# A fourth PSUM bank for the laid-out weights of a dense position's burst

## The edit

The laid-out weights go round over four banks instead of three: 6, 7, 5 and 3. Bank 3 is also one of the two banks of the key scores. So item 1 of the burst, the first to write bank 3, waits until VectorE has picked the best keys of the first half of the scores (`picked`), and the second half of the scores, where it follows a burst, waits until all of the burst's weights have been used (`v_done`). The number of banks also sets the credit of `v_done`, and so which item may be laid out when. A call of `lay_out` in the first half of a head's step, where no item was ever placed, is dropped.

```diff
-        G_BANKS = 3
+        lay_ps = work_ps + [m.ps[:, 3, :].rearrange("p (n k) -> p n k", k=P)]
+        G_BANKS = len(lay_ps)
         S_CREDIT, ROWS_CREDIT, DIAG_CREDIT, V_CREDIT, SUM_CREDIT = 2, HEADS, 2, G_BANKS, 1
...
-            def lay_out(w, c):
+            def lay_out(w, c, q):
...
                 pe.wait_ge(v_done, w.d * (2 * ITEMS) + (2 * c + 2))
-                if c == G_BANKS // 2:
+                if c == 1:
                     pe.wait_ge(dense_read, w.d + 1)
+                    pe.wait_ge(picked, q * 2 + 2)
...
-                        last = pe.matmul(work_ps[(2 * c + side) % G_BANKS][:, i, :],
+                        last = pe.matmul(lay_ps[(2 * c + side) % G_BANKS][:, i, :],
...
-                        for c in items_at(w, 2 * at):
-                            lay_out(w, c)
...
                         for c in items_at(w, 2 * at + 1):
-                            lay_out(w, c)
+                            lay_out(w, c, preparations[0][0])
...
                         if phase == TOP_A:
+                            if items_at(w, 2 * at + 1):
+                                pe.wait_ge(v_done, w.d * (2 * ITEMS) + (2 * ITEMS + V_CREDIT))
                             score(q, 1)
...
-                    dve.tensor_tensor(values, values, work_ps[n % G_BANKS][:, 0:HOT, :].rearrange("p t b -> p b t"),
+                    dve.tensor_tensor(values, values, lay_ps[n % G_BANKS][:, 0:HOT, :].rearrange("p t b -> p b t"),
```

## The computation

```python
qh = (q_tok @ Wq.T + bq).reshape(-1, H, 2, HALF)                    # H = 8 heads
sub_scores = einsum('nhcf,hcef->nhce', qh, keys)                    # the key scores, 128 keys a side
s, idx = top_k(sub_scores, 8)
all_scores, all_idx = ...                                           # 64 pairs of a head
best_s, best_pos = top_k(all_scores, 8)
indices = take_along_axis(all_idx, best_pos)                        # 8 of 16384 experts a head
x = gelu(einsum('nd,nhkd->nhk', q_tok, w_down_embed[indices]))
out = einsum('nhk,nhkd->nd', x * softmax(best_s), w_up_embed[indices])
```

## Where the time went without the edit

| | before |
|---|---|
| median of 3 runs | 8834.55 us (8831.14 to 8836.3) |
| profiled execution, its own time | 8833.32 us |
| its span | 8831.4 us |
| mean granted TensorE clock | 0.844 |
| PE busy | 7217.1 us (82%) |
| DVE busy | 6529.7 us (74%) |
| ACT busy | 4551.6 us (52%) |
| POOL busy | 6042.7 us (68%) |
| HBM | 192 GB/s over the span |

### Its profile

The page is one execution under the profiler, slowest core; times in us unless marked ns, Lnnn a source line. Parts: engine busy times, 40 slices in busy tenths (PEclk is TensorE's granted clock), DMA queues, the critical chain, the costliest instruction groups (busy, mean ns, idle before and its releaser), DMA issues.

```text
span 8831.4 us, 200729 instructions
## 1 busy us (share of the span) xinstructions
PE 7217.1 (82%) x60401; PEld 6762.2 (77%) x60401; DVE 6529.7 (74%) x33049; ACT 4551.6 (52%) x13754; POOL 6042.7 (68%) x6332
## 2 busy tenths in 40 slices
PE   8976688888888888888888888888888888888864
PEld 8964687887877877877877877877877877877863
DVE  4568777777777777777778777778778778777863
ACT  2243465565565565565565555555555555555542
POOL 0043677777777777777777777777777777777777
PEclk9999787887887887887887887888888888888875
DMA  5522576676676676675676676666666666666753
GB/s 184 168 98 81 167 227 189 216 224 186 214 223 187 212 223 187 215 222 186 215 223 187 215 220 187 219 218 190 219 215 192 215 215 193 215 215 190 223 162 100
DMA packets 599462, 1729.82 MB, mean 196 GB/s; under 512 B 132148, under 2 KB 175800, under 8 KB 598200
## 3 DMA queue, kind: packets, MB, share of 16 engines
q1 hardware_dynamic: 251712, 876.85, 30.8%
q0 software_dynamic: 294912, 805.70, 30.2%
q10 hardware_dynamic: 51688, 33.67, 1.3%
HBM read 1678.47 MB, written 18.61 MB: 192 GB/s over the span
## 4 chain that ended last, share of the span: by engine, by line
PE 57%; DVE 15%; ACT 8%; issue 7%; POOL 3%; ACTq 0%; DVEq 0%; DMA 0%; POOLq 0%
PE ps L1189 16%; PE ps L1174 12%; PE ps L1213 12%; PE ps L1203 10%; DVE big L1379 5%; PE ps L1155 3%; POOL big L990 3%; PE ps L1145 3%; ACT scratch L1080 2%; DVE scratch L1284 2%; ACT big L1055 2%; DVE big L1400 2%; ACT scratch L1007 2%; ACT scratch L1063 2%; DVE scratch L1279 1%
## 5 line engine op out<-in xcount | busy, mean ns | idle before, releaser
L990 POOL DMA_INDIRECT big<-in_table,scratch x6144 | 5851.4, 952 | 2099.7 <-issue 1921.8
L1189 PE MATMUL ps<-scratch 64*128 64x128 f32 x11776 | 1467.5, 422 | 667.6 <-DVE big L1379 555.5
L1189 PEld LDWEIGHTS ps<-scratch 64*128 64x128 f32 x11776 | 1277.4, 312 | 853.0 <-issue 757.2
L1400 DVE CUSTOM_DVE_ANT_0 big<-big,scratch 128x128 f32<-128x128 f32 x6144 | 1370.9, 287 | 706.7 <-DMA big<-in_table,scratch 706.7
L1080 ACT ACTIVATE scratch<-ident,scratch 128x128 f32<-128x128 f32 x6144 | 1874.3, 392 | 22.7 <-PE ps L1213 11.7
L1213 PE MATMUL ps<-big,scratch 128*128 128x128 f32 x12288 | 1641.1, 291 | 145.3 <-ACT scratch L1080 124.7
L1174 PE MATMUL ps<-scratch,big 128*128 128x128 f32 x11776 | 1504.4, 282 | 248.3 <-ACT big L1055 160.8
L1213 PEld LDWEIGHTS ps<-big,scratch 128*128 128x128 f32 x12288 | 1563.0, 206 | 165.9 <-ACT scratch L1080 124.3
L1174 PEld LDWEIGHTS ps<-scratch,big 128*128 128x128 f32 x11776 | 1401.1, 195 | 320.1 <-ACT big L1055 205.5
L1063 ACT ACTIVATE scratch<-scratch 128x128 f32<-128x128 f32 x2944 | 930.0, 390 | 1063.2 <-DVE scratch L1366 1063.2
L1379 DVE TENSOR_TENSOR big<-big,ps 128x512 f32<-128x512 f32 x1472 | 946.1, 684 | 657.1 <-PE ps L1189 656.9
(11 more groups left out here) (108 smaller groups left out, 5826.7 us busy)
## 6 DMA issues: line engine op xcount, KB each, us to landing
big<-in_down_t SPq DMA_DIRECT2D x736, 512.0 KB
big<-in_up_t SPq DMA_DIRECT2D x736, 512.0 KB
big<-in_table,scratch POOLq DMA_INDIRECT x6144
big<-in_x SPq DMA_DIRECT2D x168, 448.0 KB, 3.9
scratch<-hmid ACTq DMA_DIRECT2D x188, 64.0 KB
out_h<-scratch ACTq DMA_DIRECT2D x142, 64.0 KB
big<-scratch SPq DMA_DIRECT2D x35, 256.0 KB, 2.3
scratch<-big SPq DMA_DIRECT2D x35, 256.0 KB, 2.3
```

The costliest lines, as they stand in the source:

```text
L990: pool.indirect_dma_start(out=rows[:, k, :], out_offset=None, in_=table, in_offset=bass.IndirectOffsetOnAxis(ap=experts[w.buf][:, k:k + 1] ...
L1189: last = pe.matmul(work_ps[(2 * c + side) % G_BANKS][:, i, :], hot1[c % HOT_BUFS][part, i * EXP:(i + 1) * EXP], hot2[c % HOT_BUFS][part, i ...
L1400: last = dve.tensor_tensor_reduce(row, row, xn[w.buf], 1.0, 0.0, ALU.mult, ALU.add, x[:, k:k + 1])
```

## Timing with the edit

New time over old: 0.9781, so faster.

The kernel after the change takes 8644.83 us (8643.08 to 8648.26, 4 runs) against 8835.42 us for the kernel before in the same session: ratio 0.9781, 95% interval 0.9769 to 0.9794, or 190.6 us less.

A forecast was written before the change was run, and what follows sets the result against it. The prediction took GpSimd's gathers to pace the expert stage, with at most 178 us of stall to win; some 6 us in each of 23 rounds, 138 us, gave 8697 us, between 8655 and 8785.

The forecast's parts named there:

- The period inside the burst: In each burst, VectorE runs back to back: period 2.91 to about 2.48 us, twelve periods give 5.2 us.
- The last three items: At the burst's end, without one-hots, TensorE at 2.08 us an item becomes the limit; about 2.7 us come off.
- 7.9 was forecast: Whole burst: twelve periods and the last three items together shorten it by 7.9 us.
- The waits for the key scores: At both burst sides: the later head sum costs some 2.2 us, the start nothing.
- the end-side wait: Behind the burst, second-half key scores follow the last weighing; head sum comes some 2.2 us later.
- the start-side wait: At burst start, waiting for VectorE's picks costs nothing, as they precede the weighing anyway.
- The path: Expert stage: GpSimd's gathers pace the kernel; some 6 us saved in each of 23 rounds, 138 us.
- the 7.84 us: At burst end, the gather's wait for the first head sum; about 2 us of it stay.
- the net 5.7 us: Behind each burst, row buffers are released 5.7 us earlier, after the later head sum is counted.
- The floor: GpSimd's gathers: only 178 us of idle waits for another engine, so the gain is 178 us at most.
- The way to slower: Shorter burst only waited off for gathers, late scores stall GpSimd 2.2 us more each round: 8885 us; slower 0.06.

The follow-up runs named there:

- the old lead: Kernel after with four banks and all waits, but item c again waits until the first half of item c-1 is weighed: 8935.68 us.
- the kernel with the still shorter burst: Kernel after with VectorE's one-hots inside the burst cut to half of their elements (some weights wrong): 8657.75 us.

## Review

### Why the gain was larger than forecast

The main cause of the measured 190.6 us is this. A burst is the stretch in which TensorE lays out the weights of a dense position in 16 items and VectorE weighs them; there are 46. Before the change nearly every one of them lay on the path that sets the end, a path of TensorE and VectorE; the earlier start that the fourth bank allows took about 6.5 us out of the stretch from a burst's first weighing to the up table, 298 us in all; and about 190 us of that could be had before the gathers on GpSimd became the limit. Making each burst of the kernel before 2.0 us longer cost 86.3 us, which is 46 times 1.9. One more gather for each position, 120 us of GpSimd, cost nothing before the change and 117 to 120 us after it.

Point by point:

- **The period inside the burst.** Forecast: from 2.91 us to about 2.48 us, as VectorE would run back to back. Right in mechanism; it is 2.39 us. I had subtracted the idle 0.43 us, but back to back on VectorE an operation of this kind begins 0.08 us before the listed end of the one before it, so four operations of 0.68 us take 2.39 us. With the old lead and everything else of the change kept, the period was 2.91 us again and the kernel took 8935.68 us.
- **The last three items.** Forecast: TensorE limits them and 2.7 us come off. The size is right: between the end of item 12's weighing and that of the last there were 8.7 us before and 5.9 us after. The reason holds only for the last item, whose weighing waited 1.08 us for TensorE; those of items 13 and 14 followed without a gap. The burst is 9.2 us shorter in all, where 7.9 was forecast.
- **The waits for the key scores.** Forecast: the end-side wait delays the head sum by about 2.2 us, the start-side wait costs nothing. The end side is about right for one burst: with the old lead and these waits, the up table began 2.14 us later. The start side shows no wait: TensorE starts item 1 straight behind item 0, 32 matmul records in 2.06 us.
- **The path.** Forecast: GpSimd's gathers pace the kernel, a shorter burst pays only by the stall that it takes from them, once in each of the 23 rounds, and 2 us of the 7.84 us stay; 23 times 6 is 138 us. This is the step that failed. GpSimd, whose gathers stalled 177 us in all, had slack; it did not set the time. 96 more gathers, 120 us of its work, left the time of the kernel before where it was (8834.64 us). That it worked through the rest of its time without a pause only made it the next limit. What set the time was the chain through TensorE, and the page had said so: 57% TensorE and 3% GpSimd in the chain that ended last. VectorE's waits of 8.2 and 2.8 us for TensorE at the start of two bursts of a round fit that. With all 46 bursts counted, the net 5.7 us that I had forecast for one burst give 262 us, more than the slack, so the whole slack is won.
- **The floor.** Forecast: at most 178 us, the idle time of the gathers beyond their fixed gaps. The cap was the right idea and is what bounds the result, but some 10 us too tight: 27.7 us listed as "issue" were no fixed gaps. Behind a stall the second gather's gap is 1.15 us instead of 0.30, and these went with the stalls. The gathers' busy and idle time fell by 188.7 us. The low end of the range, 8655 us, is about the time of before less that 178, so with the right path and this cap the forecast would still have been some 12 us too high.
- **The way to slower.** Forecast: the shorter burst is only waited off while late scores stall GpSimd more, 8885 us. The first half of it is what happens beyond 190 us (a burst cut by another 7.6 us gained nothing, 8657.75 us). The second half did not come: no gather waits more than 0.3 us for a head sum after the change.

On the gap itself the Trainium skill (Perfetto Trace Analysis, Optimization Strategy) says that the same gap repeating on an engine that should be saturated can mean too little SBUF or PSUM for the next tile. The trace agrees: 0.43 us in each period of VectorE with three banks, none with four; with four banks and the old lead the gap was back. On the path the same page of the Trainium skill (Identifying the Most-Contended Engine) would have the engine with the highest occupancy optimised first, takes occupancy as a fair measure for GpSimd, and judges TensorE by its weight loads and not by matmul busy time. The measurement differs: after the change GpSimd is busy for 70% of the span, VectorE for 75% and TensorE's weight loads for 76%, yet 96 more gathers cost about 1.25 us each and a burst 7.6 us shorter gains nothing. The 0.30 us between two gathers counts as idle, but each gather pays it.

What stays open: why the kernel with the still shorter burst is at the median 7 to 13 us above the kernel after, with one of its four executions level with it. It was not tried what the end-side wait costs after the change if the scores of bank 2 are let go first; as shorter bursts bring nothing there, it should be nothing.

### What to carry to other kernels

An engine with a steady rate and a stall in each round need not be the limit: add a known amount of its work and see whether the time moves. Here 120 us more of gathers moved it by 0 before and by 117 to 120 after. When a wait is removed, count it for every time that it lies on the chain, and then cap the sum by the next engine's slack, which is its whole idle time less the gaps that it has when nothing holds it up. A bank borrowed from another use costs what the waits on both sides delay: 2.1 us a burst here, 97 us if the lead had not paid for it.

### What the runs showed of the hardware that was not expected

In the burst of the kernel before, TensorE's granted clock was 0.50, the level of 1.2 GHz, and the 16 matmul records of an item took 2.08 us. With the fourth bank the clock moves between both levels inside a burst: 0.68 and 0.60 in the two halves of one, and an item takes from 1.16 us to 2.08 us. With the burst shortened further it stayed at 1.00, the level of 2.4 GHz. The rows are of the kernel before, the kernel after and the kernel with the shorter burst (stretch; its length; PE, PEld, DVE, ACT, POOL busy and count; granted clock; DMA share; GB/s):

```profile
4326.00:4350.00 24.00, 18.16 (x145) 16.04 (x144) 18.15 (x33) 7.67 (x24) 15.13 (x17) 0.50 0.32 94
```
```profile
4218.00:4234.00 16.00, 11.28 (x106) 9.52 (x103) 16.00 (x28) 8.85 (x28) 12.20 (x13) 0.68 0.38 108
4234.00:4252.00 18.00, 13.21 (x114) 11.25 (x114) 16.92 (x29) 7.76 (x25) 13.58 (x15) 0.60 0.36 103
```
```profile
4216.00:4232.00 16.00, 10.53 (x154) 9.01 (x150) 15.45 (x33) 9.41 (x30) 12.26 (x13) 1.00 0.43 120
```

TensorE's busy share is the highest in the first, 18.16 of 24.00 us at the low clock, and the lowest in the last, 10.53 of 16.00 us: the busy time says how slow the matmuls were, not how many there were. By count it is 6.0 records a microsecond in the first, 6.6 and 6.3 in the two of the kernel after and 9.6 in the last. The mean clock rose from 0.844 to 0.890 with the change. No run separates what that alone gave; the kernel with the shorter burst, at 0.925, was not faster.
